# Attention stacks set whole, queries on POOL and keys on DVE, and score matmuls that read 128 rows

**Profile.** One profiled execution on the slowest core, in us unless ns is written; L12 is line 12 of the kernel. 1 busy time (PEld: TensorE's weight loads), 2 busy tenths in 40 slices (PEclk: granted clock), 3 DMA queues, 4 the chain that ended last, 5 costly groups with the idle time before them and its releaser, 6 DMA issues. The chain is left out here.

```text
span 1285.2 us, 22869 instructions
## 1 busy us (share of the span) xinstructions
PE 963.6 (75%) x6036; PEld 766.2 (60%) x6066; DVE 729.4 (57%) x2261; ACT 486.0 (38%) x1008; POOL 442.8 (34%) x472
## 2 busy tenths in 40 slices
PE   2929999998306999963670898888714999999883
PEld 2816777775203676652550676666503888888782
DVE  3525566664403666647762657788543666666554
ACT  1411444445002444420110254445403666767530
POOL 1053011001171111126516212433542566666643
PEclk9965999999657999987885589999956999999997
DMA  5857978872272112124454857774116666666154
GB/s 187 301 159 131 218 159 171 206 182 82 61 284 66 65 62 65 53 84 146 155 189 94 165 110 139 200 160 142 66 47 186 207 195 211 198 207 203 62 186 152
DMA packets 133488, 191.32 MB, mean 149 GB/s; under 512 B 15217, under 2 KB 111161, under 8 KB 130353
## 3 DMA queue, kind: packets, MB, share of 16 engines
q1 hardware_dynamic: 115728, 155.44, 45.4%
q0 software_dynamic: 10240, 27.53, 6.2%
q10 hardware_dynamic: 7456, 7.61, 1.7%
HBM read 109.65 MB, written 80.87 MB: 148 GB/s over the span
## 5 line engine op out<-in xcount | busy, mean ns | idle before, releaser
L864 DVE TENSOR_REDUCE neg_max<-ps_s 128x2 f32<-128x512 f32 x256 | 171.5, 686 | 111.9 <-PE ps_s L700 110.3
L1010 ACT ACTIVATE probs<-ps_p 128x512 f32<-128x512 f32 x256 | 150.5, 597 | 194.7 <-PE ps_p L729 191.2
L700 PE MATMUL ps_s<-k_stack,q_stack 65*128 65x256 f32 x512 | 140.2, 375 | 62.9 <-DMA q_stack<-qd 55.8
L729 PE MATMUL ps_p<-q_stack,k_stack 67*128 67x256 f32 (+1 forms) x512 | 131.4, 343 | 0.0
L700 PEld LDWEIGHTS ps_s<-k_stack,q_stack 65*128 65x128 f32 x512 | 101.9, 222 | 46.7 <-issue 28.9
L2114 POOL DMA_INDIRECT expert_parts<-ye,sum_row x96 | 104.8, 1092 | 25.1 <-issue 25.1
L729 PEld LDWEIGHTS ps_p<-q_stack,k_stack 67*128 67x128 f32 (+1 forms) x512 | 104.4, 204 | 11.8
L1226 POOL TENSOR_TENSOR m_rstd<-m_var,minus_half 128x2 f32<-128x2 f32 x16 | 11.4, 714 | 262.7 <-DVE m_var L1220 262.7
L1664 ACT ACTIVATE ht<-ps_m0ht,m_ln 128x128 f32<-128x128 f32 x160 | 60.3, 457 | 71.7 <-PE ps_m0ht L1635 71.7
L1627 PE MATMUL ps_m0h<-m_w,xgt 128*128 x160 | 76.9, 604 | 0.7 <-ACT xgt L1657 0.4
L245 PE MATMUL ps_k<-ctx,wk 128*128 128x256 f32 x128 | 39.0, 459 | 50.4 <-ACT wk L461 23.1
(11 more groups left out here) (271 smaller groups left out, 2505.6 us busy)
## 6 DMA issues: line engine op xcount, KB each, us to landing
m_w<-in_m_w SPq DMA_DIRECT2D x96, 256.0 KB, 3.5
k_stack<-kd SPq DMA_DIRECT2D x96, 128.0 KB, 4.0
q_stack<-qd SPq DMA_DIRECT2D x96, 128.0 KB, 5.6
slots_in<-zero_row SPq DMA_DIRECT2D x8, 1360.0 KB, 8.8
xe<-slots_in SPq DMA_DIRECT2D x32, 272.0 KB, 2.6
kd<-k_parts SPq DMA_DIRECT2D x32, 256.0 KB, 3.0
vd<-v_ones SPq DMA_DIRECT2D x16, 512.0 KB, 3.9
qd<-q_parts SPq DMA_DIRECT2D x32, 256.0 KB, 2.5
```

Of the source, the lines that this page charges most:

```text
L700: last = nc.tensor.matmul(bank[:, qt], QS[u][0:ROW_PAD + 1, n, qt * P:(qt + 1) * P], KS[u][0:ROW_PAD + 1, n], start=not masked, stop=not m ...
L729: last = nc.tensor.matmul(bank[:, kt], KS[u][0:rows, h, kt * P:(kt + 1) * P], QS[u][0:rows, h], start=in_rows and not masked, stop=not mas ...
L864: nc.vector.tensor_reduce(NMAX[u][:, :, n], ps_s[n % 2][:], AX.X, ALU.max, negate=True).then_inc(reduced, 1)
L1010: nc.scalar.activation(PT[:, h % NP], ps_p[h % 2][:], ACT.Exp).then_inc(probs_done, 1)
```

**Timings so far.**

- median of 3 runs: 1281.63 us (1277.23 to 1282.59)
- the profiled execution's own time: 1287.27 us
- its span in the profile: 1285.2 us
- PE (TensorE matmul) busy: 963.6 us, 75%
- DVE (VectorE) busy: 729.4 us, 57%
- ACT (ScalarE) busy: 486.0 us, 38%
- POOL (GpSimd) busy: 442.8 us, 34%
- mean granted TensorE clock: 0.874 of full speed
- first and last score matmul (L700) start: 97.7 and 894.7 us

**Task.**

```python
q = _split_heads(Q @ Wq.T + bq)
k = _split_heads(K @ Wk.T + bk)
v = _split_heads(V @ Wv.T + bv)
scores = jnp.einsum('bhqd,bhkd->bhqk', q, k) / jnp.sqrt(jnp.float32(D_K))
scores = jnp.where(mask == 0, jnp.float32(-1000000000.0), scores)
probs = jax.nn.softmax(scores, axis=-1)
attn = jnp.einsum('bhqk,bhkd->bhqd', probs, v)
attn = attn.transpose(0, 2, 1, 3).reshape(Q.shape[0], Q.shape[1], D_MODEL)
return attn @ Wo.T + bo
```

**Patch.** The four stacks now have 128 partitions instead of 67, and each is set on all of its partitions: the queries' to zero by POOL, the keys' to one by DVE. The stacks of the first buffer are set in two halves (heads 0 to 7 and 8 to 15), and the loads of each half wait for the two halves alone; the stacks of the second buffer are set by one operation each. `score` in the second layer and `shift` in both read all 128 rows, where they read 65 or 67; `score` in the first layer still reads 65. Rows that hold neither data nor maxima multiply a zero of the queries by a one of the keys.

```diff
--- before.py
+++ after.py
@@ -505,8 +505,8 @@
     HH = H // 2
     assert HH == HM
     start = p.top
-    KS = [p.sb(f"k_stack{l}{u}", [STACK, H, S], fp32r) for u in (0, 1)]
-    QS = [p.sb(f"q_stack{l}{u}", [STACK, H, S], fp32r) for u in (0, 1)]
+    KS = [p.sb(f"k_stack{l}{u}", [P, H, S], fp32r) for u in (0, 1)]
+    QS = [p.sb(f"q_stack{l}{u}", [P, H, S], fp32r) for u in (0, 1)]
     V = [p.sb(f"v{l}{u}", [P, TB, H, HV], fp32) for u in (0, 1)]
     NMAX = [p.sb(f"neg_max{l}{u}", [P, TB, H], fp32) for u in (0, 1)]
     if in_rows:
@@ -531,7 +531,7 @@
     ps_y = ps_o[:, 0].rearrange("p (t d) -> p t d", t=TB)
     X = c["x"]
 
-    first_set, stacks_set = p.sem(f"first_stacks_set{l}"), p.sem(f"stacks_set{l}")
+    q_rows_set, k_rows_set = p.sem(f"q_rows_set{l}"), p.sem(f"k_rows_set{l}")
     loaded = [[p.sem(f"kqv_loaded{l}{u}{part}") for part in (0, 1)] for u in (0, 1)]
     scored = p.sem(f"scored{l}")
     reduced = p.sem(f"max_reduced{l}")
@@ -583,15 +583,10 @@
         @block.gpsimd
         def _(pool):
 
-            nc.gpsimd.memset(QS[0][32:64].bitcast(fp32), 0.0).then_inc(first_set, 1)
-            nc.gpsimd.memset(QS[0][ROW_PAD:STACK].bitcast(fp32), 0.0).then_inc(first_set, 1)
-            nc.gpsimd.memset(KS[0][ROW_PAD:STACK].bitcast(fp32), 1.0).then_inc(first_set, 1)
-            nc.gpsimd.memset(QS[1][32:64].bitcast(fp32), 0.0).then_inc(stacks_set, 1)
-            nc.gpsimd.memset(QS[1][ROW_PAD:STACK].bitcast(fp32), 0.0).then_inc(stacks_set, 1)
-            nc.gpsimd.memset(KS[1][32:64].bitcast(fp32), 0.0).then_inc(stacks_set, 1)
-            nc.gpsimd.memset(KS[1][ROW_PAD:STACK].bitcast(fp32), 1.0).then_inc(stacks_set, 1)
-            pool.wait_ge(first_set, 4)
-            pool.wait_ge(stacks_set, 4)
+            for heads in (slice(0, HH), slice(HH, H)):
+                nc.gpsimd.memset(QS[0][:, heads].bitcast(fp32), 0.0).then_inc(q_rows_set, 1)
+            nc.gpsimd.memset(QS[1][:].bitcast(fp32), 0.0).then_inc(q_rows_set, 1)
+            pool.wait_ge(q_rows_set, 3)
 
             R.begin_pool(pool)
             if F:
@@ -648,11 +643,13 @@
                                  MT[:, part, low].bitcast(fp32)).then_inc(max_loaded[part], 16)
 
             sp.dma_start(R.gate[:], p.dram[f"m{l}_gate_w"]).then_inc(R.gate_loaded, 16)
-            sp.wait_ge(first_set, 4)
-            load(0, 0, 0)
-            load(0, 0, 1)
+            for part in (0, 1):
+                sp.wait_ge(q_rows_set, part + 1)
+                sp.wait_ge(k_rows_set, part + 1)
+                load(0, 0, part)
             load_v(0, 0)
-            sp.wait_ge(stacks_set, 4)
+            sp.wait_ge(q_rows_set, 3)
+            sp.wait_ge(k_rows_set, 3)
             load(1, 1, 0)
             if in_rows:
                 maxima(0, 0, 0)
@@ -693,11 +690,12 @@
                     pe.wait_ge(loaded[u][n // HH], (use_of(b, u) + 1) * LOADS)
                 pe.wait_ge(reduced, b * H + n + 1)
                 bank = ps_s[n % 2]
+                rows = ROW_PAD + 1 if in_rows else P
                 if masked:
                     nc.tensor.matmul(bank[:].rearrange("p t k -> p (t k)"), c["identb"][:],
                                      c["mask_qk"][:].rearrange("p t k -> p (t k)"), start=True, stop=False)
                 for qt in range(TB):
-                    last = nc.tensor.matmul(bank[:, qt], QS[u][0:ROW_PAD + 1, n, qt * P:(qt + 1) * P], KS[u][0:ROW_PAD + 1, n],
+                    last = nc.tensor.matmul(bank[:, qt], QS[u][0:rows, n, qt * P:(qt + 1) * P], KS[u][0:rows, n],
                                             start=not masked, stop=not masked or qt == TB - 1)
                 last.then_inc(scored, 1)
 
@@ -724,9 +722,8 @@
                 if not in_rows:
                     nc.tensor.matmul(bank[:], SEL[:, h % HH], MT[:, h // HH].unsqueeze(1).broadcast_to([P, TB, S]),
                                      start=not masked, stop=False)
-                rows = STACK if in_rows else ROW_PAD + 1
                 for kt in range(TB):
-                    last = nc.tensor.matmul(bank[:, kt], KS[u][0:rows, h, kt * P:(kt + 1) * P], QS[u][0:rows, h],
+                    last = nc.tensor.matmul(bank[:, kt], KS[u][:, h, kt * P:(kt + 1) * P], QS[u][:, h],
                                             start=in_rows and not masked, stop=not masked and in_rows or kt == TB - 1)
                 last.then_inc(shifted, 1)
 
@@ -787,7 +784,8 @@
                 score(0, 0, n)
             maxima_taken(0, 0)
             turn_maxima(0, 0, 1)
-            pe.wait_ge(stacks_set, 4)
+            pe.wait_ge(q_rows_set, 3)
+            pe.wait_ge(k_rows_set, 3)
             if not in_rows:
                 pe.wait_ge(maxima_set, 2)
 
@@ -909,7 +907,9 @@
 
             rinv_done = p.sem(f"rinv_done{l}")
             R.begin_dve(dve)
-            nc.vector.memset(KS[0][32:64].bitcast(fp32), 0.0).then_inc(first_set, 1)
+            for heads in (slice(0, HH), slice(HH, H)):
+                nc.vector.memset(KS[0][:, heads].bitcast(fp32), 1.0).then_inc(k_rows_set, 1)
+            nc.vector.memset(KS[1][:].bitcast(fp32), 1.0).then_inc(k_rows_set, 1)
             if not in_rows:
                 nc.vector.tensor_tensor(SEL[:], c["ident"][:, 0:HH].unsqueeze(2).broadcast_to([P, HH, P]),
                                         c["ident"][:, HH:2 * HH].unsqueeze(2).broadcast_to([P, HH, P]), ALU.add)\
```

**Estimate beforehand.** TensorE idling until the loads land was taken to lie on the path that sets the end: 1281.6 - 14.5 (fills) - 7 (clock, taken from 3 + 7 = 10) = 1260 us; 1267 without the clock's part, about 1288 if slower.

**Outcome.** The edit saved 1.4% of the run time.

The kernel takes 1264.40 us (median of 4 runs, 1258.46 to 1269.59) against 1282.11 us before (4 runs, 1277.23 to 1283.48): a ratio of 0.9862, 95% interval [0.9822, 0.9902], 17.7 us less. The span of the profiled execution is 1267.1 us (1285.2 before), the mean granted clock 0.886 (0.874 before). The four runs fall into two pairs, 1258.46 and 1259.71 us and 1269.09 and 1269.59 us. The profiled execution is that of 1269.09 us, so a wait that its trace shows need not have happened in the faster pair.

What follows compares the result with a forecast made beforehand.

Steps and rivals of the forecast that it cites:

- The fills: Start of both attention blocks: half-stack fills of 1.74 us let first loads start 7.3 and 7.2 us sooner.
- Nothing behind fills the gap, so the sum is -14.5 us.: After the sooner loads in both attention blocks: the whole gain reaches the kernel's end, -14.5 us.
- The clock, in the second layer: Second attention block: if rows read count, TensorE's half clock ends some 20 us sooner, giving 7 us.
- The clock, in the first layer: First attention block: if rows read count, TensorE's half clock ends some 10 us sooner, giving 3 us.
- The way that it named to end slower: A later stretch of some 60 us: shifted clock window leaves TensorE at half clock, costing 20 us, about 1288 us.

**Why the prediction was right in its total and wrong in the first layer.**

The forecast was 1260 us: 14.5 us less for fills and 7 for the clock. Measured were 1264.4 us, 17.7 us less than before instead of 21.6; the interval of the ratio allows 12.6 to 22.8, so the total alone does not show the miss, and the steps are judged by the traces.

- **The fills.** The forecast said that the first loads wait for POOL's third fill, that half a stack on 128 partitions takes 1.74 us, and that they start 7.2 to 7.3 us sooner. The half fill took 1.76 us; counted from the opening of each attention the first load went from 10.54 to 2.84 and 2.94 us, and the first score matmul from 19.1 and 19.0 to 11.4 and 11.5, so 7.5 to 7.7 us sooner. That step held.
- **"Nothing behind fills the gap, so the sum is -14.5 us."** This is the step that failed. It held in the second layer: with the fills changed alone that layer took 7.8 us less. In the first it took 5.0 us less, and in the whole change, clock included, 3.5. What stood behind the gap were transfers. With the fills changed alone TensorE waited 2.4 us there for a stack load. In the whole change it waited 1.6 us for that load and 6.15 us for the row maxima of the second batch, as much together as the loads had gained, and fell to half clock for 6.8 us. In the kernel before, these maxima landed at 141.33 us, 0.9 us before TensorE began that batch; now TensorE came 3.2 us sooner, counted from the first score, and they came 3.9 us later. What holds them is the fill of 2.5 MB (cleared expert slots and expert weights) that the same queue carries ahead of them: with that fill issued behind the last batch's transfers, the maxima landed 39.4 us after the first score instead of 47.5, the wait for them and the second low spell were gone, and the first layer took 234.4 instead of 243.5 us in the profiles. In the kernel's time the loss is less plain: with the fill moved the kernel took 20.9 us less than the kernel before (1258.2 us), against 17.7 for the change, and two of the change's own four runs took 1258.5 and 1259.7 us.
- **The clock, in the second layer.** The forecast guessed, at a little better than even odds, that rows read count, and gave 7 us of 20 to that layer. The guess was right and the size too: there 128 rows with the fills of before took 8.4 us off, the fills alone 7.8, and the two together 15.0. TensorE's half clock (0.50, 1.2 GHz) ended 19.7 us after the first shifted score before, 12.0 with the fills alone, and 2.1 to 4.3 us in the four kernels that read 128 rows.
- **The clock, in the first layer.** The forecast gave it 3 us. The clock rose sooner, 5.5 us after the first shifted score instead of 16.4, but in the profiled execution this earned nothing, since the speed was spent waiting for the maxima: with 67 rows in this layer alone and the rest of the change the layer took 242.0 us, with 128 rows 243.5. The totals do not settle it (15.2 us less than before with 67 rows, 17.7 with 128, on two chips). With 128 rows and no sooner start the first layer even became 4.6 us slower, which ate over half of the second layer's 8.4 us: that kernel took 1278.3 us against 1279.2 before.

So the main cause of the measured 17.7 us: the sooner loads give about 12.5 us (fills alone: ratio 0.9908), and the sooner full clock in the second layer about 7 (fills alone 230.4 us, with 128 rows 223.2). In the profiles the fills alone took 5.0 and 7.8 us off the two layers, and the 128 rows another 7.2 off the second, while they put 1.5 back on the first (243.5 us against 242.0): 5.0 + 7.8 + 7.2 - 1.5 = 18.5, which is the 3.5 + 15.0 of the change. The layer lengths are of one profile each, so an amount like the 1.5 us is no more certain than such a single look, and the 9.1 us between the first layers with the fill in its place and with it moved may partly be chance: the profiled execution of the one lay 4.7 us above its kernel's median, the other 1.7 below.

That the total came within 4.4 us is in part luck. The forecast took 7 of its 10 us for the clock out of doubt whether the rows count, and not because it saw that the first layer would give nothing. The way that it named to end slower, half clock over a whole later stretch of some 60 us, was not seen: outside the attentions no stretch changed by more than 2.1 us. (By its own terms that way gives 1281.6 - 14.5 + 20 = 1287 us, not 1288.)

Not settled is why one of the parts of the fill's last transfer landed at 129.73 us when the others had landed by 125.62, and why the stack load and the maxima behind it came as late as they did. The late part by itself is not what the change brought: before, it landed at 137.82 and the others by 133.65. But the stack load behind it then ended 3.1 us after that part, and in the change 5.5. No run took this apart.

On the clock, the Trainium skill, page "TensorE: Matmul & The Clock Gate", section "Part 1: The HAM clock gate", says that "the default state is throttled, and activity releases the throttle", by how busy the PE has been recently. The two levels agree with the traces. But with 65 and 67 rows TensorE was busy 8.00 of 8.00 us at 0.50 (120 to 128 and 728 to 736 us before), and the same columns at 128 rows (in the first layer in the shifted scores alone) came to 1.00: being busy did not release it there, and the measurement decides. The Trainium skill, page "TensorE: Matmul & The Clock Gate", section "Step-by-step: what each phase is for", says that a weight load's time goes by columns, not rows. The traces agree: at half clock a pair of these loads took 0.78 us with 67 rows and with 128, and a pair of the matmuls 0.99 us with either.

**What to carry to other kernels.**

Where operands use part of the array's rows and the granted clock stays at half although TensorE is busy, filling the unused rows with zeros against ones may bring the full clock at no cost per matmul; compare the rows of the stretch before and after. Count a sooner start only as far as the next thing that is just in time: look for transfers that now land shortly before their use, here with 0.9 us to spare. Where a gain is missing, compare the stages: reading 128 rows, with loads as late as before, changed the total by 0.9 us and the two layers by +4.6 and -8.4.

**What the runs showed of the hardware.**

Reading rows that hold only zeros against ones brought the full clock sooner: 48 of 128 rows held data in the second layer (row 64 holds a zero against a one there, no maxima; the maxima of the first layer lie in rows 65 and 66), and the clock rose 2.1 to 4.3 us after the first shifted scores in four kernels, against 12.0 and 19.7 us with 65 rows in two. With 128 rows a pause of 1.6 to 2.8 us in the first layer left the clock at 1.00; with 65 and 67 rows one of 2.4 us was followed by 13.7 us at half, in one execution of each. In the second layer the first 16 scores alone, which pause for the reduction on DVE between pairs, did not raise it even with 128 rows: 6.07 busy us of 8.00 at 0.50 in 712 to 720 us of the kernel with 128 rows and loads as late as before, whose shifted scores began at 727.70.
